# Attention with the denominator and value matmuls deferred by two iterations

### What does this kernel compute?

```python
content = jnp.einsum('bhik,bhjk->bhij', q, k) / scale
offsets = jnp.clip(idx[None, :] - idx[:, None], -w, w) + w      # w = 128
rp  = jnp.einsum('bhik,rk->bhir', q, Wr) + br
pos = jnp.take_along_axis(rp, jnp.broadcast_to(offsets, (b, h, s, s)), axis=-1)
attn = jax.nn.softmax(content + pos, axis=-1)
out = jnp.einsum('bhij,bhjk->bhik', attn, v)
```

### Which lines change?

The single deferred closure `lag` becomes a list `pending`. In an iteration the oldest entry is run once two are waiting, so `den_pv` of `i - 2` follows the scores of `i`. At the end of a block of 32 iterations the two that are left are run in order. The buffers, the waits and the work are the same.

```diff
-        lag = None
+        pending = []
...
                 t_qk = P.mark("tensor", "sPe")
-                if lag is not None:
-                    lag()
-                    lag = None
+                if len(pending) >= 2:
+                    pending.pop(0)()
                 P.wait("scalar", "sPe", t_qk)
                 P.wait("scalar", "sPe", pvden_done.get(i - 3, 0))
...
-                lag = den_pv
+                pending.append(den_pv)
                 consume_steps(i)
-            if lag is not None:
-                lag()
-                lag = None
+            while pending:
+                pending.pop(0)()
```

### Where does the old version spend its time?

One profiled execution on the slowest core, in us unless ns is written; L12 is line 12 of the kernel. 1 busy time (PEld: TensorE's weight loads), 2 busy tenths in 40 slices (PEclk: granted clock), 3 DMA queues, 4 the chain that ended last, 5 costly groups with the idle time before them and its releaser, 6 DMA issues.

```text
span 5875.7 us, 58339 instructions; the slowest of 8 cores (5855.6 to 5875.7 us)
## 1 busy us (share of the span) xinstructions
PE 4074.9 (69%) x16435; PEld 1126.4 (19%) x16557; DVE 1946.1 (33%) x4058; ACT 1580.4 (27%) x1928; POOL 618.8 (11%) x1152
## 2 busy tenths in 40 slices
PE   2545431688687877876786877878818999339996
PEld 0212110111111111111121111111103333013332
DVE  1131323232322332322322323221154445354544
ACT  1212110334343333343343333434411111101110
POOL 2000001010010010110100100100001211001210
PEclk8878775555555555555555555555559999669998
DMA  6111111010011000000100100100013443204442
GB/s 141 61 45 56 36 59 40 12 37 14 24 36 28 17 28 25 28 21 21 35 17 19 39 13 24 36 10 1 1 29 44 64 66 58 57 8 65 61 70 58
DMA packets 127457, 220.64 MB, mean 38 GB/s; under 512 B 23278, under 2 KB 76914, under 8 KB 126132
## 3 DMA queue, kind: packets, MB, share of 16 engines
q0 software_dynamic: 105408, 187.08, 15.4%
q1 hardware_dynamic: 21748, 29.82, 1.4%
HBM read 235.73 MB, written 63.05 MB: 51 GB/s over the span
## 4 chain that ended last, share of the span: by engine, by line
PE 53%; DVE 16%; DMA 9%; ACT 8%; issue 7%; DVEq 4%; ACTq 2%; POOL 1%; POOLq 0%; SPq 0%
PE PP L247 22%; PE PA L247 8%; PE PV L247 8%; PE PD L247 7%; PE PB L247 6%; DVEq L257 4%; DMA rp_hbm<-big 3%; DVE f32c L263 3%; DMA k_hbm<-bfc 2%; ACT bfc L879 2%; PE PP L804 2%; DMA big<-v_hbm 1%; ACTq L260 1%; ACT big L879 1%; DVE PP L775 1%
## 5 line engine op out<-in xcount | busy, mean ns | idle before, releaser
L247 PE MATMUL PP<-big 128*128 128x512 bf16 x5262 | 1286.4, 394 | 305.6 <-DVEq L257 113.4
L247 PEld LDWEIGHTS PP<-big 128*128 128x128 bf16 x5376 | 499.4, 100 | 1093.2 <-issue 644.1
L247 PE MATMUL PD<-bfc,ones_bf 128*1 128x512 bf16 (+1 forms) x1516 | 473.4, 577 | 195.9 <-DVE bfc L892 49.4
L879 ACT ACTIVATE bfc<-PA 128x1024 bf16<-128x1024 f32 x344 | 352.3, 1024 | 876.4 <-PE PA L247 864.2
L1221 DVE TENSOR_TENSOR f32s<-f32s,PP 128x512 f32<-128x512 f32 x544 | 374.0, 688 | 268.1 <-PE PP L247 268.0
L247 PE MATMUL PV<-bfc,big 128*64 128x512 bf16 x1376 | 437.6, 634 | 0.0
L879 ACT ACTIVATE bfc<-PB 128x1024 bf16<-128x1024 f32 x344 | 351.8, 1023 | 287.3 <-PE PB L247 285.8
L1182 ACT ACTIVATE f32c<-PP 128x512 f32<-128x512 f32 x256 | 152.9, 597 | 912.1 <-PE PP L247 909.6
L247 PE MATMUL PA<-f32s,big 64*128 64x512 bf16 x1024 | 316.6, 613 | 81.2 <-POOLq L92 81.2
L247 PE MATMUL PP<-f32s,ones_bf 64*1 64x512 bf16 (+1 forms) x256 | 71.4, 602 | 361.8 <-DVEq L257 361.8
L247 PE MATMUL PB<-f32s,big 64*128 64x512 bf16 x1024 | 312.0, 605 | 0.0
(11 more groups left out here) (175 smaller groups left out, 3122.5 us busy)
## 6 DMA issues: line engine op xcount, KB each, us to landing
big<-wupT POOLq DMA_DIRECT2D x288, 128.0 KB, 5.3
big<-wdnT POOLq DMA_DIRECT2D x144, 256.0 KB, 8.8
rp_hbm<-big POOLq DMA_DIRECT2D x256, 128.0 KB, 2.0
bfc<-rp_hbm POOLq DMA_DIRECT2D x256, 96.0 KB, 2.2
f32s<-xT POOLq DMA_DIRECT2D x64, 256.0 KB, 4.8
x_own<-xT POOLq DMA_DIRECT2D x32, 256.0 KB, 7.9
k_hbm<-bfc SPq DMA_DIRECT2D x64, 128.0 KB, 1.9
v_hbm<-bfc SPq DMA_DIRECT2D x32, 256.0 KB, 2.0
```

What stands on the lines that cost most here:

```text
L247: E.matmul(d, l, r, start=st, stop=sp, tile_position=tp, skip_group_check=True), sem, 1)
L879: sop(lambda E, pa=pa, pc=pc: E.activation(pchunk[pc][:, :], pa[:, 0:1024], AF.Exp))
```

### How fast was the old version?

| | |
|---|---|
| time, median of 3 runs | 5874.12 us (5870.77 to 6007.18) |
| time of the profiled execution | 5877.29 us |
| its span, slowest core | 5875.7 us |
| busy over the span: PE, DVE, ACT, POOL | 69%, 33%, 27%, 11% |
| busy from 2260 to 2680 us: PE, DVE, ACT, POOL | 328.17, 119.61, 156.54, 39.91 of 420 us |
| granted TensorE clock there | 0.50 |
| mean of one exponential of 128x1024 (line 879) | 1024 ns |

### Did it help?

New time over old: 0.9751, so faster.

| | before | after |
|---|---|---|
| time, median | 5883.32 us (10 runs) | 5732.78 us (5728.95 to 5772.43, 9 runs) |
| ratio after to before | | 0.9751, 95% interval 0.9715 to 0.9788 |
| time and span of the profiled execution | 5877.29 and 5875.7 us | 5727.12 and 5725.6 us |
| attention on core 2, start of the first score to start of the last output matmul | 1068.79 to 4229.74 us = 3160.9 us | 1070.63 to 4086.66 us = 3016.0 us |
| granted TensorE clock from 2260 to 2680 us | 0.50 | 0.50 |

What follows compares the result with a forecast made beforehand. The prediction took TensorE, in order at clock 0.50, to set the attention's pace at 2.17 us per iteration. Its terms, 133.6 + 20 - 15 - 17 = about 122 us saved from 5874, gave 5752 us, between 5705 and 5845.

Steps and rivals of the forecast that it cites:

- 133.6 us for exponentials and copies should nearly go: At the denominator and value matmuls: waits for exponentials and band copies, longest 1.8 us, nearly vanish under 2.17 us of cover.
- 20 of the 31.4 us behind vector drains should go: At the denominator and value matmuls: of 31.4 us waited behind vector drains, longest 3.8 us, 20 us go.
- 17 us should return in the preparation: At the preparation steps' matmuls: about 17 us return as waits, since their VectorE, ScalarE and DMA chains stay as long.
- 15 us should be kept at the block starts: At each block's start: the 0.46 us wait moves to the third score group, 32 x 0.46 = 15 us kept.
- The rival in the forecast: Three score groups per block start lose 0.46 us, all removed waits return in preparation: 5918 us; no separate chance given.

### Why was the prediction right?

The forecast was 5752 us, in a range of 5705 to 5845; the median is 5732.78 us. The main cause is the one it gave: before the change TensorE, which sets the pace of the attention and takes its matmuls in order, stood still for 164.9 us (core 2) at the denominator matmuls until an exponential, a band copy or a mark of VectorE (a semaphore count that it raises when an instruction is done) was there. With two iterations of delay instead of one, 2.17 us more of its own work lies in between, no wait there is left, and the attention stage is 144.9 us shorter. With the new order kept and only the waits put back, the kernel took 5918.87 us, 1.0057 of the time of before, so the order without the freedom brings nothing.

Point by point, on core 2:

- **133.6 us for exponentials and copies should nearly go.** They went: 133.3 us of such waits before, none after. All were shorter than the 2.17 us of cover; the longest was 1.96.
- **20 of the 31.4 us behind vector drains should go.** This step failed. All 31.6 us left the denominators, but seven waits of 3.76 or 3.77 us, one per preparing pair, came back as seven of 3.55 to 3.57 us at the next position-product matmul. The cause is a VectorE chain of the preparation (the end-column override of the first query tile). By the kernel's text the denominators of a chunk without band copies wait for VectorE's latest mark, whatever work it belongs to, so they waited for this chain without needing it. The next position products wait for the two `PP` buffers, which the kernel hands back only at the end of the chain, though only its first two adds read them. Without that chain the waits at those matmuls fell from 38.8 to 1.7 us.
- **17 us should return in the preparation.** 39.1 us did (38.8 at the position products, 0.3 at the edge products), the moved 24.9 us (7 x 3.56) among them. Taken together with the term above, a net gain of 3 us was expected and there was a loss of 7.5.
- **15 us should be kept at the block starts.** This was too careful: 3.0 us were left, at 12 of 32 starts and mostly 0.25 us each. At each of the other 20 the trace has matmuls of the preparation ahead of the third score group, as at 2046.55 us, and those fill the time; at the 12 it has none.
- **Not in the sum:** the waits for the reciprocal went from 261.3 to 253.5 us, 7.8 less, and other waits by 2.5 us. A further 11.8 us is in no row of waits: TensorE's busy time in the stage fell by 10.5 us, from 2505.3 to 2494.8 with the same matmuls, and pauses too short to be listed by 1.3. There are 137 waits fewer, so this is 0.086 us each; as an estimate, it is the overlap of neighbouring groups that a wait ends, for a score group's row is 0.61 us long where the next group starts after 0.54.
- **Sum as measured:** 133.3 + 31.6 - 39.1 - 3.0 + 7.8 + 2.5 + 11.8 = 144.9 us.

The forecast's sum was about 122 us, so it was 23 us short. That it came no further off is partly luck: the 10.5 us lost on the moved waits and the 12 us too many that were kept at the block starts nearly cancel, and the 22.1 us that were in no term make up the rest.

The forecast took the waits as given and didn't ask where they came from. They came mostly from the preparation of the next pair: its band add and band exponential stand ahead of the attention's exponential in the queues of VectorE and ScalarE and made it start 2.63 us after its scores where 0.76 us is usual. The pair that prepares nothing had 4.4 of the 164.9 us and gained 4.3 us from the change, the one ahead of it 19.4. With the band operations cut to 2 columns the kernel before took 5737.74 us by itself, its waits at the denominators fell to 75.3 us, and the change then gained 42.7 us of the attention stage where it had gained 144.9. Of these, 63.4 us stand in the first two blocks of the pairs: 26.4 are the seven long waits behind the override chain, and the rest belongs mostly to other steps of the preparation, as far as the last pair's 4.4 us tells; no run of the kernel before took those steps away.

The rival in the forecast, that score groups would now wait for the exponential two back and that the removed waits would all return, is not what happened: 3.0 us came back at the scores `PA`, and 39.1 us in the preparation.

The Trainium skill, "Perfetto Trace Analysis", section "Optimization Strategy", advises to look for the gaps on the engine that limits, find which instruction updates the awaited semaphore, and make that dependency start sooner or finish faster. Here the dependency was not made faster at all; the consumer was moved back instead: next to a band step the exponential starts 2.64 us after its scores as it did before (2.63), and TensorE's gap of 1.70 us there is gone.

### What carries over to other kernels?

When an engine that works in order sets the pace, sum its waits at one consumer and compare the longest with the work that one more iteration of delay would put in between: waits under 2.17 us (the longest was 1.96) went entirely, longer ones of 3.77 us moved on to the next matmul that waited for the same VectorE chain. Ask what makes the producer late; if it is other work ahead of it in its own queue, either a deeper delay at the consumer or shorter work in that queue gets the time back, and the two gains overlap: of the attention stage the deferral took 144.9 us, the short band operations 119.9, both together 162.6. Here the work was shortened by leaving most of the band out, which is a test and no way to compute the layer.

### What did the runs show that was not expected?

- With the waits put back ahead of the deferred matmuls most of the waits there were about 0.21 us longer than before the change (1.70 to 1.92 and 1.21 to 1.42 us), and the attention stage came out 23.7 us over that of before. Why 0.21 us is open.
- Leaving out the override chain of two query tiles, which ran on an engine with 34% busy time, made the attention stage 77.5 us shorter: 37.1 us were waits of the position products, and 39.1 us waits for the reciprocal, which the chain had held up at the end of one block per pair.
- TensorE's granted clock stayed at 0.50, its level of 1.2 GHz, from 2260 to 2680 us, though its busy time there rose from 321.43 to 336.24 of 420 us (core 2). In the last block after the change, from 4023 to 4085 us, TensorE is busy in all of the 62.00 us, and the clock is 0.50 there too.
